# A float32 transpose and one more product a pair in the attention pass of a graph network

### What does this kernel compute?

```python
scores = (qe * ke).reshape(-1, H, hd).sum(-1) * float(hd) ** (-0.5)
smax = jax.ops.segment_max(scores, tgt, num_segments=N)
ex = jnp.exp(scores - smax[tgt])
denom = jax.ops.segment_sum(ex, tgt, num_segments=N)
w = ex / denom[tgt]
msg = (ve.reshape(-1, H, hd) * w[:, :, None]).reshape(-1, E)
attn_out = jax.ops.segment_sum(msg, tgt, num_segments=N)
```

### What does the change do?

In "attend", the cast and Sb fall away: PE transposes the float32 S itself with the float32 identity, into float32 space of the same bank, and ScalarE's copy to lt casts to bf16. After each pair's `mix`, PE also makes a product of a bf16 matrix of ones with 512 columns of ones into bank 6, which nothing reads. The tile of ones is set once at the start of the pass by VectorE; in "mlp" only the semaphore that tells of it is another.

```diff
-                            act.copy(lt[0:parts, p % 2, :, :], turned_at(p, parts) if kind == "mlp" else turned_b(p, parts)).then_inc(turned_out, 1)
+                            act.copy(lt[0:parts, p % 2, :, :], turned_at(p, parts) if kind in ("mlp", "attend") else turned_b(p, parts)).then_inc(turned_out, 1)
...
-                        def copy_nodes(g, p):
-                            act.wait_ge(s_ready, part(g, p) + 1)
-                            act.wait_ge(turned, part(g, p) + 1)
-                            act.copy(Sb[:, p, :, :], S[:, p, :, :]).then_inc(nodes_ready, 1)
...
-                            pipeline(act, [(9, pick_meta), (7, copy_nodes), (6, evacuate), (3, exponent)])
+                            pipeline(act, [(9, pick_meta), (6, evacuate), (3, exponent)])
...
-                                pe.wait_ge(nodes_ready if kind == "attend" else s_ready, q + 1)
+                                pe.wait_ge(s_ready, q + 1)
...
+                                elif kind == "attend":
+                                    last = nc.tensor.transpose(turned_at(p, WN)[:, k, :], S[:, p, k, :], ident[:, :])
...
                             last.then_inc(mixed, 1)
-                            if kind == "mlp":
+                            if kind in ("mlp", "attend"):
                                 nc.tensor.matmul(bank(6, P, 512), ones_b[:, :], steady[:, :], start=True, stop=True)
...
+                        if kind in ("mlp", "attend"):
+                            v.memset(steady[:, :], 1.0).then_inc(steady_made, 1)
```

More of the change, by code:

```diff
@@ L833, in edge_pass @@
                     rows_in = [sem(f"rows_in{p}") for p in range(PARTS)]
+                if kind in ("mlp", "attend"):
                     steady = sb("steady", [P, 512], BF16)
+                    steady_made = sem("steady_made")
                 dl = (lambda p: mslot[:, p, :, 2]) if kind == "rel" else (lambda p: mslot[:, p, :, 1])
@@ L851, in edge_pass @@
                     local_at = bank(6, P, NL * P)
+                if kind == "score":
+                    Sb = sb("Sb", [P, PARTS, PART, WN], BF16)
                 if kind in ("score", "attend"):
-                    Sb = sb("Sb", [P, PARTS, PART, WN], BF16)
                     product_seen = sem("product_seen")
@@ L856, in edge_pass @@
                     dmax = sb("dmax", [P, MSGS, PART, HEADS])
-                    nodes_ready, shifted = sem("nodes_ready"), sem("shifted")
+                    shifted = sem("shifted")
                     stored = [sem(f"stored{p}") for p in range(PARTS)]
@@ L1112, in _ @@
                             pe.wait_ge(pairs_made, 2)
-                        if kind == "mlp":
-                            pe.wait_ge(cleared, 1)
+                        if kind in ("mlp", "attend"):
+                            pe.wait_ge(steady_made, 1)
                         def pick_local(g, p):
@@ L1283, in _ @@
                             if kind == "mlp":
-                                v.memset(steady[:, :], 1.0).then_inc(cleared, 1)
                                 v.memset(hm[:, :, :, D + 1:D + 2], 1.0).then_inc(cleared, 1)
@@ L1295, in _ @@
                             if kind != "attend":
-                                dve.wait_ge(cleared, 3)
+                                dve.wait_ge(cleared, 2 if kind == "mlp" else 3)
                         if kind == "gcn":
```

### What did one profiled run look like?

One profiled execution on the slowest core, in us unless ns is written; L12 is line 12 of the kernel. 1 busy time (PEld: TensorE's weight loads), 2 busy tenths in 40 slices (PEclk: granted clock), 3 DMA queues, 4 the chain that ended last, 5 costly groups with the idle time before them and its releaser, 6 DMA issues. The chain is left out here.

```text
span 4437.2 us, 127022 instructions
## 1 busy us (share of the span) xinstructions
PE 3407.8 (77%) x30897; PEld 2801.7 (63%) x30898; DVE 3298.1 (74%) x11732; ACT 1348.1 (30%) x6580; POOL 2980.9 (67%) x3315
## 2 busy tenths in 40 slices
PE   2577328888758888569996999969998488887886
PEld 2111116666545555469995999969998377776776
DVE  8999614444467777789997999979998767666666
ACT  0000014344334444442223222232222222222664
POOL 3777767777537777457775777757777277775554
PEclk9799757787775555589997999979999655555787
DMA  6111123333312222311112111121112355555332
GB/s 195 48 50 52 50 75 80 79 81 80 51 40 52 53 52 52 46 46 52 51 52 50 51 51 52 52 49 51 52 51 49 86 153 152 152 153 116 100 97 75
DMA packets 310757, 325.21 MB, mean 73 GB/s; under 512 B 112648, under 2 KB 255161, under 8 KB 310554
## 3 DMA queue, kind: packets, MB, share of 16 engines
q0 software_dynamic: 98496, 203.54, 19.1%
q1 hardware_dynamic: 212183, 120.77, 10.0%
HBM read 252.62 MB, written 71.46 MB: 73 GB/s over the span
## 5 line engine op out<-in xcount | busy, mean ns | idle before, releaser
L921 POOL DMA_INDIRECT hop_gbuf<-table,hop_slot x1122 | 1088.1, 970 | 486.0 <-issue 300.4
L921 POOL DMA_INDIRECT layer_gbuf<-table,layer_slot x880 | 837.1, 951 | 367.8 <-issue 197.5
L1128 PE MATMUL PS<-held,hop_nodes 125*128 125x128 bf16 x14850 | 929.1, 220 | 0.5 <-DVE hop_nodes L1321 0.5
L1128 PEld LDWEIGHTS PS<-held,hop_nodes 125*128 125x128 bf16 x14850 | 881.2, 98 | 10.1 <-DVE hop_nodes L1321 1.7
L1383 DVE TENSOR_TENSOR acc<-PS,acc 125x129 f32 (+3 forms) x2640 | 646.4, 285 | 257.8 <-issue 177.3
L921 POOL DMA_INDIRECT scores_gbuf<-tab_kv,scores_slot x440 | 432.4, 983 | 209.6 <-issue 120.8
L354 POOL DMA_INDIRECT dst_rows<-places_rowbuf,places_placebuf x416 | 431.2, 1037 | 190.2 <-issue 130.3
L1009 ACT COPY hop_lt<-PS 96x256 bf16<-96x256 bf16 x660 | 242.8, 368 | 1032.7 <-PE PS L1145 972.2
L1203 PE MATMUL PS<-hop_hm,hop_S 128*125 128x129 f32 x2640 | 450.2, 294 | 69.0 <-DVE acc L1383 63.0
L1203 PE MATMUL PS<-layer_hm,layer_S 128*125 128x130 f32 (+1 forms) x1760 | 435.9, 392 | 56.0 <-DVE acc L1383 43.3
L1321 DVE TENSOR_SCALAR hop_nodes<-lines,node_id 125x384 bf16 (+1 forms) x1650 | 465.9, 336 | 13.0 <-PE PS L1128 8.0
(11 more groups left out here) (383 smaller groups left out, 6529.8 us busy)
## 6 DMA issues: line engine op xcount, KB each, us to landing
edge_v<-scores_gbuf SPq DMA_DIRECT2D x220, 128.0 KB, 2.1
attend_gbuf<-edge_v SPq DMA_DIRECT2D x220, 128.0 KB
hop_gbuf<-table,hop_slot POOLq DMA_INDIRECT x1122
dst_rows<-places_zeros SPq DMA_DIRECT2D x1, 14960.0 KB
layer_rows<-dst_rows SPq DMA_DIRECT2D x220, 68.0 KB
layer_gbuf<-table,layer_slot POOLq DMA_INDIRECT x880
places_rowbuf<-in_edge_attr_dram SPq DMA_DIRECT2D x51, 256.0 KB
scores_gbuf<-tab_kv,scores_slot POOLq DMA_INDIRECT x440
```

Source lines behind the costliest of these rows:

```text
L921: pool.indirect_dma_start(out=gbuf[:, p, k, :], out_offset=None, in_=table, in_offset=bass.IndirectOffsetOnAxis(ap=slot[:, p, k:k + 1], ax ...
L1128: last = nc.tensor.matmul(local_at[:, b * P:(b + 1) * P], nodes[:, p, i, b * P:(b + 1) * P], held3[:, w0 + i, c, :], start=False, stop=(w0 ...
```

### How long did it take before?

| | before |
|---|---|
| time, median of 3 runs | 4439.65 us (4435.41 to 4442.08) |
| time of the profiled execution | 4438.94 us |
| its span | 4437.2 us |
| busy PE, VectorE (DVE), ScalarE (ACT), GpSimd (POOL) | 77%, 74%, 30%, 67% |
| mean granted clock of PE | 0.774 |

### What was expected?

PE, full beside VectorE at full clock, would exceed it at 1.12 us a pair; 22 turns of 12.3 against 13.6 us save some 27 us, cut to 23 for some clock drops: 4416 us, range 4395 to 4454 us.

### What happened to the run time?

Change in run time: -0.24%.

The changed kernel takes 4428.82 us (median of 7 runs, 4424.98 to 4432.06) against 4439.65 us before (7 runs): 0.9976 of the time, 95% interval 0.9965 to 0.9987, so 10.8 us less. The profiled execution of the changed kernel took 4429.08 us, its span is 4427.4 us, 9.8 us shorter than before. The attend pass shows nearly all of it. Its first one-hot starts at 4101.4 and its last at 4389.8 us, 288.4 us apart; before it was 298.0 us.

A forecast was written before the change was run, and what follows sets the result against it.

The forecast's parts named there:

- the cast on ScalarE sets nothing: In attend, the removed 0.40 us ScalarE cast was said to set nothing at either clock.
- the clock stays near 1.00: In attend, denser PE work on both sides of the turn's boundary could keep the granted clock near 1.00.
- a pair takes about 1.12 us of PE: Attend pair at full clock: PE from 0.85 to about 1.12 us, with 0.21 for the product and 0.05 more per transpose.
- The 0.85 us taken for PE before: PE's time for an attend pair at full clock before the change, the base to which the new work was added.
- the stop at the boundary: At VectorE's register load between turns, PE's idle time shrinks to about 0.8 us, costing a turn about 1 us.
- a drop of the clock costs about 1.5 us: Each turn boundary in attend that still drops the clock was said to lose about 1.5 us.
- the favourable turn: Attend turn with the clock near 1.00: 11.2 us plus about 1 us, 12.3 against 13.6; 22 turns save some 27 us.
- the other side: Clock still falls at each boundary, pairs pay the product at 0.50: 2 to 3 us over the favourable turn, near 4458 us; slower 0.21.

### Why was the prediction right in direction and too large in size?

The main cause: the extra product keeps PE's granted clock at 1.00 through the attend pass, where before it fell in every turn, and a turn of ten pairs becomes 13.23 us instead of 13.64 us. With the product alone added to the kernel before, the time fell by 10.1 us; with the float32 transposes alone, and no cast, by 0.15 us, which is nothing within an interval of 4 us; with both by 10.8 us. What the clock is worth is seen with the product alone, where both kinds of turn do the same work: 12.9 us at 1.00 and 14.0 us at 0.88, and PE's busy time differs by the same 1.1 us (10.05 against 11.16 us). The gain is small because fourteen of the 19 turns before, at 0.87, lasted 13.32 us, hardly more than 13.23; 6.5 of the 7.9 us saved in 19 turns come from the five at 0.76 and 0.65.

Point by point:

- That the cast on ScalarE sets nothing. Right as far as shown: with the cast gone and no product there was no gain. The longer transposes could hide a small one.
- That the clock stays near 1.00 if PE is denser. Right: 19 of 19 turns at 1.00, none before. The Trainium skill, "TensorE: Matmul & The Clock Gate", section "What's actually happening", says that the throttled state is the default and that activity releases it. The trace agrees: with the product alone added, 13 of 19 turns stood at 1.00.
- That a pair takes about 1.12 us of PE. Too large, and its own terms, 0.85 + 0.21 + 2 x 0.05, make 1.16 us. Between the starts of PE's rows a pair takes 0.21 (transposes), 0.06 (mix), 0.21 (product) and 0.49 us (sums), 0.97 us together, and from addition to addition 0.94 us. The 0.21 us of the product and the 0.1 us more of the transposes were sized well. The 0.85 us taken for PE before was not all PE's: with bf16 transposes a pair's transposes, mix and sums take 0.11, 0.06 and 0.46 us from start to start, 0.63 us. The rest was slack between PE's rows (in the kernel before, at full clock, 0.15 to 0.34 us passed from a pair's mix to its sums), into which the new work went first.
- That the stop at the boundary, where VectorE loads its registers, shrinks to 0.8 us of PE's idle time and about 1 us of a turn. This is the step that failed. PE still waits 1.30 us for VectorE's first addition (1.60 before), and the step over this load costs 2.3 us beyond a pair. And a turn has a second stop, which the prediction left out: PE's own load of 20 registers, half a turn away from VectorE's, costs 1.5 us. The turn at full clock was put at 12.3 us, 11.2 us of pairs and about 1 us of stop; it measured 13.2 us, 9.4 us of pairs and 3.8 us of stops. The two errors, 1.8 us too much and 2.8 us too little, partly cancelled, and that is luck: with the pairs sized right and the stop as it was, the forecast would have been further off. With the load of PE taken out of the loop the turn fell to 11.73 us and the kernel by another 30.8 us, at an unchanged clock of 1.00.
- The error fell wholly on the saving because the turn before, 13.6 us, was read from the trace with both stops in it, while the turn after was built up from pairs with one small stop. The excess of the 13.6 us was put down to the clock. How little the clock could give is seen with the product alone: its turns at 1.00 last 12.9 us, so even a clock that never falls was worth about (13.64 - 12.9) x 22 = 16 us there. By the trace the change got 9 of them; its turns at 1.00 are 0.3 us longer, with the longer transposes, which takes the rest.
- That a drop of the clock costs about 1.5 us. Near: 1.1 us, 14.0 against 12.9 us with the product alone.
- The sums. With 1.16 us a pair the favourable turn is 12.6 us and saves some 22 us, not 27. For the other side, 2 to 3 us over a turn of 12.3 us end at 4455 to 4477 us, and 4458 us is the low end of that.

The way to the other side, a clock that still falls in every turn, did not occur in any run that had the product. What a fall costs is seen in single turns: with both parts and a product of 256 columns, a turn in which the clock fell lasted 14.3 us, 1.2 us more than one in which it did not; 2 to 3 us were expected, with 512 columns.

### What carries over to other kernels?

Do not build the time after from one engine's steps and hold it against a measured time before: cut the measured time into the same steps first, and see that they add up, here ten pairs of 0.94 us and two register loads of 3.8 us together. In this loop two engines each load registers once a turn, at different places, so it stops twice, and each stop halted the other engine too: PE stood 1.30 us until VectorE's first addition, and VectorE 0.75 us until PE's sums. Work that nobody reads can pay through the clock, but it is worth only what the clock's low stretches cost in the turn, read turn by turn beside the granted clock, and not the factor of two between the clock's levels.

### What was not expected of the hardware?

- Longer transposes alone raised the clock: with float32 instead of bf16 transposes and no product, 12 of 19 turns stood at 1.00, against none of 19 before. The Trainium skill, "TensorE: Matmul & The Clock Gate", Part 4: PE-mode transpose, says that a transpose does not count as busy for the clock in the same way. This run speaks against it, since the transposes were the only work of PE that grew, but does not settle it: the cast fell away with them, which changes when PE's work comes, and the two were not separated.
- 512 columns more a pair, 2.1 us of PE's time a turn, made a turn at 1.00 only 0.1 us longer (13.06 to 13.14 without the product, 13.19 to 13.27 with it). VectorE is busy 9.2 to 9.5 us of these turns, 0.92 to 0.95 us a pair, so it and the two stops set most of the turn; this is read from the busy times and was not tested.
- Loading 20 registers stops VectorE for 1.9 us and costs a turn 2.3 us; on PE it costs 1.5 us. The two times are 0.10 and 0.08 us a register. PE's price is shown by taking its load out; VectorE's is read from where the load stands, and no run took it out.
